# Attention step of VectorE: mask and maximum of the new unit before the scaling of the older one

## What was changed

In each step, VectorE's mask and maximum of unit s (`v_unit_begin`) stand ahead of the scaling of unit s-1 and the copy of four transposed blocks (`v_unit_end`) and of the evictions, and no longer behind them. Nothing else is changed; the instructions are the same.

```diff
         for s in range(len(STEPS)):
+            v_unit_begin(v, s)
             v_unit_end(v, s)
             if s >= 1:
                 for ch in ENDED[s - 1]:
                     if not by_act(ch):
                         v_evict(v, ch)
-            v_unit_begin(v, s)
             for tt in range(NT):
```

## What the kernel has to compute

```python
# x: (8, 2048, 2048), one batch element per core
x = layernorm(x + attn(x))     # 16 heads of 128, window of 256 keys, 16 global tokens
x = layernorm(x + ffn(x))      # int32 weights made float, hidden size 5632

def attn(x):
    xg = concat([global_tokens, layernorm(x)])
    Q, K, V = xg @ Wq.T, xg @ Wk.T, xg @ Wv.T
    p = softmax(Q @ K.T * scale + band_mask)     # row i sees keys i-255..i and the 16 globals
    return (p @ V)[G:] @ Wo.T + x
def ffn(x):
    return down(silu(gate(x)) * up(x))
```

## Where the time went without the edit

| | before |
|---|---|
| median of 3 runs | 2821.85 us (2800.73, 2821.85, 2948.57) |
| the profiled execution | 2801.66 us, span of its slowest core 2799.7 us |
| spans of the 8 cores in it | 2789.0 to 2799.7 us, granted clock 0.988 to 0.991 |
| PE / DVE / ACT / POOL busy | 96% / 61% / 29% / 11% |
| chain that ended last | PE 85%, DVE 4%, DMA 4%, issue 3%, ACT 2%, POOL 2% |
| DVE mask (L1123), maximum (L1126) of one unit in the timeline | 0.29 us, 0.44 us |
| 400 to 800 us | PE busy 397.62 us, DVE 258.01 us, ACT 213.60 us |
| 800 to 1200 us | PE busy 378.90 us, DVE 237.70 us, ACT 116.92 us |

### One profiled run, no edit

One profiled execution on the slowest core, in us unless ns is written; L12 is line 12 of the kernel. 1 busy time (PEld: TensorE's weight loads), 2 busy tenths in 40 slices (PEclk: granted clock), 3 DMA queues, 4 the chain that ended last, 5 costly groups with the idle time before them and its releaser, 6 DMA issues.

```text
span 2799.7 us, 44606 instructions; the slowest of 8 cores (2789.0 to 2799.7 us)
## 1 busy us (share of the span) xinstructions
PE 2690.5 (96%) x13553; PEld 1260.8 (45%) x13553; DVE 1707.2 (61%) x3391; ACT 817.0 (29%) x1615; POOL 304.6 (11%) x457
## 2 busy tenths in 40 slices
PE   5899999999998999999999999998999999999995
PEld 2444444454443444444444444443444444444442
DVE  5556666676555646666666663554676667754846
ACT  5445555555444222222222221100122222211012
POOL 1100000000000001100000000313200000000516
PEclk9999999999999999999999999999999999999998
DMA  9367886686353446644444446768756655555656
GB/s 245 68 110 158 165 181 144 144 181 143 86 99 75 159 168 213 165 85 89 91 89 83 86 91 221 179 161 178 129 118 134 133 119 114 119 143 155 207 154 221
DMA packets 129586, 392.20 MB, mean 140 GB/s; under 512 B 10448, under 2 KB 65616, under 8 KB 106448
## 3 DMA queue, kind: packets, MB, share of 16 engines
q0 software_dynamic: 31504, 166.21, 34.9%
q1 hardware_dynamic: 97856, 223.14, 24.4%
HBM read 444.36 MB, written 94.37 MB: 192 GB/s over the span
## 4 chain that ended last, share of the span: by engine, by line
PE 85%; DVE 4%; DMA 4%; issue 3%; ACT 2%; POOL 2%; DVEq 0%; ACTq 0%; POOLq 0%; SPq 0%
PE bank L540 37%; PE bank L685 17%; PE bank L438 11%; PE bank L475 8%; PE bank L456 7%; PE bank L575 1%; PE bank L614 1%; ACT P L1452 1%; DMA WF<-wfsp 1%; DVE nmax L1126 1%; DVE bst L775 1%; DMA WV<-wv 1%; DMA wfsp<-WR 1%; DMA WGU<-wgu 1%; POOL YT L1666 1%
## 5 line engine op out<-in xcount | busy, mean ns | idle before, releaser
L540 PE MATMUL bank<-XS,WS 128*128 128x512 bf16 x2112 | 498.6, 379 | 1.8 <-ACT SVC L1535 1.8
L438 PE MATMUL bank<-xnT,WQK 128*128 128x512 bf16 x2048 | 473.7, 380 | 0.0
L685 PE MATMUL bank<-WF,HF 128*128 128x512 bf16 x1584 | 343.9, 379 | 0.8 <-DVE HF L1151 0.8
L540 PE MATMUL bank<-XQ,WS 128*128 128x512 bf16 x1408 | 333.9, 380 | 6.5 <-DVE bank L982 6.5
L540 PE MATMUL bank<-XQ,WGU 128*128 128x512 bf16 x1408 | 332.4, 379 | 0.0
L540 PEld LDWEIGHTS bank<-XS,WS 128*128 128x128 bf16 x2112 | 206.3, 98 | 251.4 <-issue 3.3
L438 PEld LDWEIGHTS bank<-xnT,WQK 128*128 128x128 bf16 x2048 | 198.5, 98 | 212.6 <-issue 2.7
L946 DVE TENSOR_TENSOR WS<-WGU 128x1024 bf16<-128x1024 bf16 x440 | 288.4, 689 | 4.6 <-PE bank L685 4.4
L989 DVE TENSOR_TENSOR TC<-bank,SVC 128x512 f32<-128x512 f32 x88 | 60.9, 692 | 319.0 <-ACT SVC L1535 319.0
L456 PE MATMUL bank<-WV,xnT 128*128 128x512 bf16 x1024 | 243.0, 389 | 7.7 <-DMA WV<-wv 5.6
L685 PEld LDWEIGHTS bank<-WF,HF 128*128 128x128 bf16 x1584 | 154.7, 98 | 188.3 <-issue 2.1
(11 more groups left out here) (149 smaller groups left out, 3002.7 us busy)
## 6 DMA issues: line engine op xcount, KB each, us to landing
WGU<-wgu POOLq DMA_DIRECT2D x88, 1024.0 KB, 8.2
WF<-wfsp SPq DMA_DIRECT2D x140, 512.0 KB, 4.5
WR<-wd POOLq DMA_DIRECT2D x44, 512.0 KB, 7.1
wfsp<-WR SPq DMA_DIRECT2D x44, 512.0 KB, 4.7
wfsp<-WX SPq DMA_DIRECT2D x44, 384.0 KB, 6.4
XB<-x SPq DMA_DIRECT2D x16, 1024.0 KB, 9.9
WQK<-wqk POOLq DMA_DIRECT2D x16, 1024.0 KB, 12.8
XO<-x SPq DMA_DIRECT2D x16, 1024.0 KB, 5.1
```

The costliest lines, as they stand in the source:

```text
L438: ins = t.matmul(bank[:, :], w, xnT[:, m * T + b * 512:m * T + (b + 1) * 512], start=start, stop=stop)
L540: ins = t.matmul(bank[:, :], w[:, m * 128:(m + 1) * 128], xv[:, :, m * 128:(m + 1) * 128], start=fresh and m == 0, stop=m == 7, skip_group ...
L685: ins = t.matmul(B[banks[ti]][:, :], h_form(p, ep, k, gg, jj, ti), WF[p][kib][:, j * 512:(j + 1) * 512], start=fresh and gg == 0 and jj == ...
```

## Expected

TensorE was taken to bound the long attention steps, VectorE's loop the last 64. Long steps +3 to +8 us (masked copy, late evictions) and short steps 0 to -6 us gave about +3 on 2801: 2804 us, within 2788 to 2832.

## On the chip

Slower: a run takes 0.86% more time than it did.

| | before | after |
|---|---|---|
| median of 14 runs | 2803.02 us | 2825.87 us |
| ratio after / before, 95% interval | | 1.0086 [1.007, 1.0101] |
| mean span of the 8 cores in the profiled execution | 2794.3 us | 2818.4 us |
| granted clock | 0.988 to 0.991 | 0.987 to 0.991 |

The medians take in executions in which one die or both were disturbed (up to 3287 us before, 3212 us after), the ratio does not. On some 2801 us, 1.0086 is +24 us. The granted clock and the instructions are the same, so the time is in waits.

The account below looks back on a forecast made before the run.

Parts of the forecast that it names:

- What bounds the kernel: Attention steps: TensorE sets the pace in the long ones (3.31 us), VectorE's loop in the last 64 (2.35 us).
- the wait for the exponential: Last 64 steps: 0.83 us of each 2.35 us step, leaves VectorE's loop but buys nothing by itself.
- The masked copy in the long steps: Every fourth long step: 3.1 us against about 2.8 to 3.3, losing 0.1 us in each of 48 groups.
- The short steps: Last 64 steps: loop 2.4 us against 2.35, evictions fall under TensorE's round trip, 0 to -6 us.
- The output projection: Within the last 64 steps: no loss of its own was forecast for its later evictions.
- The strong way to slower: 240 steps: evictions and weight pieces delay masks, TensorE waits 0.25 us each, 2862 us; slower by over 2%: chance 0.06.

## Looking back

### Why the prediction was wrong: one term too small, one of the wrong sign, one missing

**The main cause.** The kernel became 24 us slower because VectorE's mask now waits for TensorE's scores with the scaling still behind it, while TensorE's next step can't begin without that scaling. This ring of scores, mask, maximum, reciprocal, scaling and transpose takes 2.44 us, and 2.95 to 3.1 us where a masked copy of four transposed blocks hangs on it, and it is a floor for the step: of 255 steps 5 were below 2.43 us, 4 of them the first step of a head, whose unit is narrower. With it heads 0 to 14 grew by 13.3 us. Taking 0.33 us out of the ring (the reciprocal done ahead of the mask) brought the short steps from 2.44 to 2.11 us and the whole kernel back to 0.9994 of the time before [0.9983, 1.0006]. A second, smaller cause is the late eviction in the output projection, 7.5 us.

**What bounds the kernel: right.** The prediction said that TensorE sets the pace in the long steps and VectorE's loop in the short ones, and that the wait for the exponential (0.83 us of a short step) would buy nothing. With the new order only in the 144 steps of heads 0 to 11 without the copy, some 90 us of that wait went and the time stayed (1.0007 [0.9996, 1.0019]). In the short steps of the changed kernel the wait went too, and they did not become shorter.

**The masked copy in the long steps: right in mechanism, too small.** The prediction gave 0.1 us in each of 48 steps, about 5 us, for a new length of 3.1 us against steps of "about 2.8 to 3.3 us". The 47 steps of heads 0 to 11 that carry the copy took 2.94 us in the mean before, 32 of them less than 3.0 and some only 2.55, and 3.13 us after: 0.18 us each, 8.5 us, with the new length as predicted (most between 3.04 and 3.1). With the old order put back in one step of four, these, heads 0 to 11 were 0.6 us longer than before instead of 8.5. The mis-sized part is the length before: it was taken from one such step of 3.31 us (3.19 from scores to scores), longer than most, and should have been read from all of them.

**The short steps: wrong in sign.** The prediction set a new loop of 2.4 us against 2.35 before, let evictions fall under TensorE's round trip, and came to 0 to -6 us for the last 64 steps; heads 12 to 14 alone lost 4.8, and with the output projection it was 13.4. Each duration was nearly right (2.44 against 2.4), and the eviction's move really gives: moved alone, with scaling and mask in their old order, it made these heads 7.6 us shorter. The step that failed is the comparison of the two loops as averages. Before, VectorE scaled a unit ahead of TensorE's need, and short and long steps evened out: TensorE waited mainly in the steps with the masked copy (3.26 us in the mean, of which it was busy for 2.36), and of the 48 steps of these heads 22 were below 2.43 us, some as short as 1.68; the mean was 2.66. After, every step has to wait for its own scores, and only 3 are below 2.43. The steps with neither the copy nor the products of probabilities and values grew from 2.26 and 2.12 us to 2.46 and 2.52, those with the copy fell only to 3.08, and those with the products, which TensorE's own work fills, stayed at 2.97 and give nothing back to the others: 2.76 in the mean. The swap of scaling and mask, without the eviction's move, costs 12.4 us here.

**The output projection: missing from the sum.** The prediction put the later evictions of these steps at nothing. In the output projection two banks take turns, and the chain that starts in step 250, 251 or 252 needs the bank whose eviction VectorE does in that same step. Behind the mask's wait for the scores and the scaling it came late: the three steps took 7.05, 6.26 and 6.94 us instead of 4.73, 4.17 and 3.80, 7.5 us in all, and TensorE's wait for the evicted rows went from 2.4 to 9.2 us. With these evictions alone put back ahead of the mask, the three steps took 4.61, 4.17 and 3.80 us, and the ratio to before fell from 1.0086 to 1.0052. Of the evictions in heads 0 to 14, whose chains take turns on three banks, the same move cost nothing (with only the evictions moved, heads 0 to 11 were 1.1 us shorter). The Trainium skill, "Perfetto Trace Analysis", section Matmuls, says that independent groups should rotate through PSUM banks so that one's evacuation overlaps the next one's matmuls; the trace agrees, and shows that with two banks it is the eviction's place in VectorE's step that decides if there is an overlap.

**The strong way to slower: not this one.** It had evictions and weight pieces pushing each mask behind its scores, at 0.25 us in each of 240 steps. VectorE waited for the scores before the mask in 233 steps, for 227.7 us in all, so it was early, not late; and in the 144 long steps without the copy, with evictions and weight pieces behind the mask, nothing was lost.

Of the +24 us, about 2 lie outside attention; no run tells whether the change has to do with them.

### What to carry to other kernels

The idle time of an engine that isn't the bottleneck can be harmless because its result is handed over early, ahead of the next engine's need: here VectorE's wait for the exponential stood ahead of a scaling that TensorE did not need yet. Before reordering such an engine's step, write down the ring that each order makes (what a step waits for first, what it hands over last, and who waits for that), and compare the ring with every single step length of the bottleneck, not with their mean. The later place of the evictions cost nothing here with three banks in turn, and 4.6 us (7.5 with the swap) in three steps with two, so look at the two kinds apart; and what can be done before the awaited input arrives (here a reciprocal of 0.15 us and its 0.18 us of latency) belongs ahead of the wait.

### What the runs showed of the hardware that was not expected

Small operations of VectorE weigh more in a ring than their busy time says: the reciprocal's 0.15 us came with 0.18 us until the scaling could use it, and 0.33 us a step went when both were moved away. In the other direction, recorded durations overlap: the reciprocal, which doesn't use the maximum, started 0.36 us after the start of a maximum of 0.44 us (850.96 to 851.32), and the second scaling 0.20 us after the start of the first, of 0.29 us. A ring is better summed from starts than from durations.
